# Vision tower, four layers: projection and 16-head attention of layers 0 and 2 put in one block, values placed six heads at a time

## The diff under test

- `project_attend` holds projection and attention of layer 0, and of layer 2, in one block. Its units go by halves of the columns: first everything for images 0 to 7, then for images 8 to 15. The first score step (layer 2) or the first two (layer 0) are issued between units; the exp of step 0 follows the last eviction. The second half of the units goes to banks 4 to 7.
- The key builds are shared anew, and wait for the units that they need. Layer 0: ScalarE 12 builds, VectorE 5, GpSimd 15 (before: 8, 5 and 19). Layer 2: ScalarE 4, VectorE 3, GpSimd 9 (before: 4, 2 and 10). GpSimd, not ScalarE, blanks `q_left`.
- The filler ahead of the first score steps goes, and two filler matmuls stand ahead of step 2.
- Values are written to scratch with a column of ones behind each head (16 x 17), and heads are put in classes of six (0 to 5, 6 to 11, 12 to 15), so that `v_bd` is filled by 6 transfers, not 32. The columns of q and k are permuted for it on the host. The latent attention takes this part of the change too, but keeps its separate projection block.

```diff
+SLOT_HEADS = (0, 6, 12, 1, 7, 13, 2, 8, 14, 3, 9, 15, 4, 10, 5, 11)
...
+        CLASS = HEADS // REP + 1
...
...
             def clear(pool):
-                pool.memset(v_bd[:, :, :, 0:HD], 0.0).then_inc(s_clear, 1)
-                pool.tensor_copy(v_bd[:, :, :, HD],
-                                 spread(const("vmask37"), "p (a h) -> p a h", [P, IMAGES, HEADS], a=1))\
-                    .then_inc(s_clear, 1)
-            def place(sp, heads):
-                src = v_dram[0:TOKENS, :].rearrange("(b j) (h d) -> j b h d", j=SEQ, h=HEADS)
-                sp.wait_ge(s_clear, 2)
...
+            def place(sp):
+                src = vh_dram[0:TOKENS, :].rearrange("(b j) n -> j b n", j=SEQ)
+                sp.wait_ge(s_clear, 1)
+                for r in range(REP):
+                    heads = min(CLASS, HEADS - CLASS * r)
+                    at, c0 = r * SEQ, r * CLASS * (HD + 1)
                     for j0, j1 in ((0, WIDE), (WIDE, SEQ)):
-                        sp.dma_start(v_bd[at + j0:at + j1, :, hd, 0:HD], src[j0:j1, :, hd, :]).then_inc(s_placed, 16)
+                        sp.dma_start(v_bd[at + j0:at + j1, :, r, 0:heads, :].rearrange("p b g d -> p b (g d)"),
+                                     src[j0:j1, :, c0:c0 + heads * (HD + 1)]).then_inc(s_placed, 16)
             return v_bd, s_clear, s_placed, clear, place
...
+            by_act = ((0, 0), (0, 1), (1, 0)) if second else ((1, 0),)
+            ON_DVE = (0, 0, 3, 2) if second else (3, 0, 0, 0)
+            BETWEEN = (0, 0, 0, 3) if second else (0, 3, 0, 3)
...
+            def act_probs(act, n):
+                act.wait_ge(s_shift, n + 1)
+                if n >= 2:
+                    act.wait_ge(s_pt, n - 1)
+                act.activation(probs[:, n % 2, :],
+                               shifted[:, n % 2, :, :].rearrange("p h j -> p (h j)"),
+                               ACT.Exp, scale=scale).then_inc(s_probs, 1)
...
+            def pe_scores(pe, n):
+                if n != REST:
+                    if upto(by_pool, bunch(n)):
+                        pe.wait_ge(s_kbd, upto(by_pool, bunch(n)))
+                    if upto(by_dve, bunch(n)):
+                        pe.wait_ge(s_kbd_v, upto(by_dve, bunch(n)))
+                    by_now = len([own for own in by_act if own[0] <= bunch(n)])
+                    if by_now:
+                        pe.wait_ge(s_kbd_a, QUAD * by_now)
+                    for name in QUERIES:
+                        made(pe, name, bunch(n) // 2)
...
+            def of_block(b, g):
+                out = ps[:, b, 0:REP * CLASS * (HD + 1)].rearrange("p (r g d) -> p r g d", r=REP, g=CLASS)
+                return out[:, 0:NR[g], g, :]
...
+            def pe_steps(pe, scored, blank, ahead=(0, 0, 2, 0, 0)):
+                for n in range(1, STEPS + 2):
+                    if scored <= n < STEPS:
+                        stay_awake(pe, ahead[n], 7)
+                        pe_scores(pe, n)
+                    if n == STEPS:
+                        pe.wait_ge(s_read, STEPS)
+                        pe.wait_ge(s_pfm, 2 * REST + 2)
+                        rest_values(pe, range(0, BLOCKS // 2))
+                    if 0 <= n - 1 < STEPS:
+                        e = n - 1
+                        if e == 0:
+                            blank(pe)
+                        if e >= 1:
+                            pe.wait_ge(s_pfm, 2 * e)
+                        if e < len(BETWEEN):
+                            stay_awake(pe, BETWEEN[e], 5)
...
+                        rest_values(pe, range(BLOCKS // 2, BLOCKS)).then_inc(s_av, 1)
+                    if 0 <= n - 3 < REST:
+                        pe_contexts(pe, n - 3)
...
+            def dve_keys(dve, n):
+                if by_dve[n]:
+                    for m in range(NMM):
+                        made(dve, KEYS[m], n // 2)
+                for b, m in by_dve[n]:
+                    key_build(dve, b, m).then_inc(s_kbd_v, 1)
...
+                                          ALU.subtract).then_inc(s_shift, 1)
+                        if n + 2 < BUNCHES:
+                            dve_keys(dve, n + 2)
...
+            def dve_first_keys(dve):
+                dve_keys(dve, 0)
+                dve_keys(dve, 1)
...
+        def project_attend(tag, layer, placed, ctx_fm, fms, biases, v_bias, then=None, mixing=None, v_fm=None, v_tm=None,
+                           mask=None, mask_op=None):
+            second = "eq" in fms
+            both = ("k", "ek", "q", "eq") if second else ("k", "q")
+            units = [("v", m, half) for m in range(KT) for half in range(2)] if second else []
+            units += [(name, m, half) for half in range(2) for name in both for m in range(KT)]
+            halfway = len(units) - len(both) * KT
+            upper = (4, 7, 5, 6, 4, 5, 7, 6) if second else (4, 5, 6, 7)
+            banks = [i % 4 if i < halfway else upper[i - halfway] for i in range(len(units))]
+            on_dve = [i % 2 == 1 and i < halfway for i in range(len(units))]
+            KEYS_AFTER = {8: ((0, 0),), 10: ((0, 1),), 13: ((1, 0),)} if second else {2: ((1, 0),)}
+            SCORES_AFTER = {13: 0, 17: 1} if second else {5: 0}
+            EXP_AFTER = 17 if second else 7
             with ExitStack() as st:
-                k_bd = sb(f"{tag}_k_bd", [P, IMAGES, NMM, KT, QUAD, SEQ], where=st)
-                if second:
-                    q_left = sb(f"{tag}_q_left", [P, NMM, KT, IMAGES * STRIDE], where=st)
-                    probs = sb(f"{tag}_probs", [P, 2, FULL], where=st)
-                else:
...
-                ON_DVE = (4, 1, 0, 0) if second else (2, 0, 0, 0)
-                by_act = ((2, 1), (3, 1)) if second else ((1, 0),)
-                AHEAD = (8, 4, 0, 0, 0) if second else (8, 6, 4, 0, 0)
-                BETWEEN = (0, 0, 0, 3) if second else (3, 3, 0, 3)
...
+                    def _(pe):
+                        pe.wait_ge(loaded[layer], 16)
+                        for i, (name, m, half) in enumerate(units):
+                            before = [j for j in range(i) if banks[j] == banks[i]]
+                            if before:
+                                evicted(pe, before[-1])
+                            elif i >= halfway and mixing is None:
+                                pe.wait_ge(s_vout, min(2 * (banks[i] - 3), TILES))
+                            elif i >= halfway:
+                                mixing["bank_free"](pe, banks[i])
+                            w = weight(f"{layer}_{name}")
+                            for k in range(KT):
+                                mm = pe.matmul(ps[:, banks[i], 0:HALF], w[:, k, m * P:(m + 1) * P],
+                                               x_fm[:, k, half * HALF:(half + 1) * HALF],
+                                               start=(k == 0), stop=(k == KT - 1))
+                            mm.then_inc(s_unit, 1)
+                            if mixing is not None and i == 3:
+                                pe.wait_ge(s_vout, TILES)
+                                pe.wait_ge(s_pads, 1)
+                            mixed("pe", pe, i)
+                            if i in SCORES_AFTER:
+                                att["pe_scores"](pe, SCORES_AFTER[i])
+                        def banks_4_to_7(pe):
+                            for i in range(len(units) - 4, len(units)):
+                                evicted(pe, i)
+                        att["pe_steps"](pe, len(SCORES_AFTER), banks_4_to_7)
+                    @block.vector
+                    def _(dve):
+                        dve.wait_ge(loaded["rows"], 16)
+                        for t in range(TILES):
+                            src = ps[:, 4 + t // 2, (t % 2) * D:(t % 2 + 1) * D]
+                            dve.tensor_tensor(v_tm[:, t, :, 0:HD], src.rearrange("p (h d) -> p h d", d=HD),
+                                              v_bias.rearrange("p (h d) -> p h d", d=HD), ALU.add).then_inc(s_vout, 1)
+                        for i in range(halfway + 1):
+                            if on_dve[i]:
+                                dst, src, bias = target(i)
+                                dve.wait_ge(s_unit, i + 1)
+                                dve.tensor_scalar(dst, src, bias, None, ALU.add).then_inc(s_done_v, 1)
+                            mixed("dve", dve, i)
+                        att["dve_first_keys"](dve)
+                        att["dve_steps"](dve)
+                    @block.scalar
+                    def _(act):
+                        for i in range(len(units)):
+                            if not on_dve[i]:
+                                dst, src, bias = target(i)
...
+                            if i == 4 if second else i == 2:
+                                act.preload_act_table(ACT.Exp)
+                            if i == EXP_AFTER:
+                                att["act_probs"](act, 0)
+                        act.wait_ge(s_pads, 3 if second else 1)
```

(132 more changed lines are left out.)

495 lines of the change are left out of this document (237 added, 258 removed).

## The computation

```python
attention of layer 0 (16 images of 37 tokens, 16 heads of 16):
  q, k, v = x @ Wq, x @ Wk, x @ Wv (+ biases);  eq, ek = x @ Weq, x @ Wek
  v = v + 0.3 * amp * (cos, sin of a phase) * (v @ mix, and its roll)       # per token and head
  scores = (q @ k^T + decay[i, j] * (eq @ ek^T)) / 4
  ctx = softmax(scores) @ v
  x = layernorm(ctx @ Wo + bo, ...)
attention of layer 2:
  scores = (q @ k^T) * log_sparse_mask / 4;  ctx = softmax(scores) @ v;  h = h + ctx @ Wo + bo
feed-forward part of layer 2, first half (latent attention):
  q, k, v from low-rank latents, half of each head rotated; causal mask
  ctx = softmax(q @ k^T / 4) @ v;  out = ctx @ Wo
every layer: such an attention and a mixture of experts, on tokens [16 x 37, 256] in float32
```

## Where the time went without the edit

| what | us |
|---|---|
| median of three runs | 751.5 (750.11 to 756.46) |
| span of the profiled execution | 760.1 |
| its layer 0: projection, attention | 41.5 to 68.3, 69.1 to 107.0 |
| its layer 2: projection, attention | 406.9 to 415.1, 416.5 to 445.0 |
| its latent attention of layer 2: projection, attention | 464.4 to 482.1, 483.0 to 509.1 |
| granted clock of TensorE, 69.1 to 84.9 and 84.9 to 107.0 | 0.94 and 0.89 of full |
| granted clock of TensorE, 406.9 to 445.0 | 1.00 of full |

### Profiler output for the unedited kernel

The page is one execution under the profiler, slowest core; times in us unless marked ns, Lnnn a source line. Parts: engine busy times, 40 slices in busy tenths (PEclk is TensorE's granted clock), DMA queues, the critical chain, the costliest instruction groups (busy, mean ns, idle before and its releaser), DMA issues. The chain is left out here.

```text
span 760.1 us, 19172 instructions
## 1 busy us (share of the span) xinstructions
PE 683.2 (90%) x7307; PEld 516.5 (68%) x7307; DVE 419.2 (55%) x1088; ACT 244.9 (32%) x577; POOL 267.3 (35%) x308
## 2 busy tenths in 40 slices
PE   7998789899888889989998898999998899889996
PEld 5776679744333768854476786786435678889996
DVE  4846657776665264767634755656792565612211
ACT  1034321145555033134512511434463162111110
POOL 2427532335553230144323434701462312243220
PEclk9999899999999999999999999999999999989999
DMA  9502239744443439565522256201563133937403
GB/s 354 245 1 50 21 117 389 265 120 133 140 141 102 149 85 409 204 207 179 169 92 50 22 206 230 22 5 37 169 221 113 54 35 119 366 102 283 157 26 106
DMA packets 77120, 112.03 MB, mean 147 GB/s; under 512 B 44070, under 2 KB 57575, under 8 KB 74087
## 3 DMA queue, kind: packets, MB, share of 16 engines
q1 hardware_dynamic: 66469, 88.26, 35.2%
q0 software_dynamic: 6144, 15.21, 6.5%
q10 hardware_dynamic: 4418, 7.33, 2.6%
HBM read 96.68 MB, written 14.11 MB: 146 GB/s over the span
## 5 line engine op out<-in xcount | busy, mean ns | idle before, releaser
L284 PE MATMUL ps<-const_sb 128*128 128x128 f32 x1210 | 155.7, 284 | 10.2 <-DMA const_sb<-in_consts 4.7
L284 PEld LDWEIGHTS ps<-const_sb 128*128 128x128 f32 x1210 | 146.8, 198 | 17.5 <-issue 12.1
L2073 PE MATMUL ps<-l_w,const_sb 128*32 (+1 forms) x236 | 98.0, 545 | 13.4 <-ACT const_sb L2161 9.0
L2073 PEld LDWEIGHTS ps<-l_w,const_sb 128*32 128x32 f32 (+1 forms) x236 | 26.8, 121 | 58.0 <-issue 54.3
L1064 PE MATMUL ps<-x_fm,w_sb 128*128 128x296 f32 x208 | 54.9, 415 | 4.8 <-PEq L241 4.4
L2115 PE MATMUL ps<-l_w,row_sb 128*32 (+1 forms) x214 | 55.7, 387 | 0.6 <-ACT row_sb L2189 0.6
L312 POOL TENSOR_TENSOR norm_r<-norm_ve,const_sb 128x2 f32<-128x2 f32 (+1 forms) x27 | 19.6, 725 | 92.4 <-DVE norm_ve L305 67.1
L1064 PEld LDWEIGHTS ps<-x_fm,w_sb 128*128 128x128 f32 x208 | 38.9, 190 | 18.2 <-issue 6.2
L2073 PE MATMUL ps<-w_sb,const_sb 128*64 128x512 f32 x104 | 49.2, 595 | 0.0
L420 ACT ACTIVATE x_fm<-ps 128x256 f32<-128x256 f32 x35 | 12.3, 383 | 106.8 <-PE ps L393 106.7
L1981 POOL DMA_INDIRECT l0e_y_scratch<-row_sb,l0e_rows_u x26 | 26.6, 1024 | 43.3 <-ACT row_sb L2208 41.4
(11 more groups left out here) (549 smaller groups left out, 1518.3 us busy)
## 6 DMA issues: line engine op xcount, KB each, us to landing
l_w<-in_l_experts SPq DMA_DIRECT2D x1, 8704.0 KB, 26.8
l_w<-in_l_experts SPq DMA_DIRECT2D x1, 8192.0 KB
expert_w<-in_l_experts SPq DMA_DIRECT2D x4, 2048.0 KB
l_more_w<-in_l_experts SPq DMA_DIRECT2D x4, 2048.0 KB
l1e_own_gu<-in_l_experts SPq DMA_DIRECT2D x11, 704.0 KB
w_sb<-in_l_biases SPq DMA_DIRECT2D x52, 128.0 KB
l_w<-in_l_experts SPq DMA_DIRECT2D x1, 6144.0 KB, 20.6
l2e_own_gu<-in_l_experts SPq DMA_DIRECT2D x11, 512.0 KB
```

Source lines behind the costliest of these rows:

```text
L284: pe.matmul(ps[:, bank, 0:P], ident, ident, start=True, stop=True)
L2073: mm = pe.matmul(to[c * R:(c + 1) * R, :], xg_fm[:, r % 2, k, c * R:(c + 1) * R], own_gu[:, c - 1, r % 2, c0:c0 + wide] if c else whole(wh ...
```

## Expected

The prediction took a chain of dependent steps, with no engine full, to set the end where the change acts. Savings of 8 + 4 + 0.5 = 12.5 us off 751.5 gave 739 us, range 732 to 746.

## Timing with the edit

New time over old: 0.984, so faster.

The kernel after takes 740.11 us (median of four runs, 738.47 to 741.85) against 753.8 us for the kernel before (750.11 to 756.46); the ratio is 0.984, with a 95% interval of 0.9807 to 0.9873. That is 1.3 to 1.9% faster. The 753.8 us are of four runs. Later executions of the kernel before had medians of 751.5 us (19 runs) and 750.1 us (7 runs), against which the gain is 11.4 and 10.0 us. The profiled execution is one of 738.47 us, with a span of 736.7 us.

A forecast was written before the change was run, and what follows sets the result against it.

The forecast's parts named there:

- Layer 0, 8 us forecast: Layer 0's projection and attention: score steps inside the projection and earlier keys were to save 8 us.
- the first transposes would start 7.4 us earlier: Layer 0: softmax runs under the last projection units, so transposes of probabilities start near 71.5 instead of 78.9.
- GpSimd's last keys: Layer 0: GpSimd, free from the mixing at 64.4, was to end 15 builds at 76.3 instead of 83.7.
- the step with the last tokens of all images: Layer 0: this step, which needs every key, opens 7.4 us earlier; its 6.1 us may fall a little.
- Layer 2, 4 us forecast: Layer 2: the first transposes were to start near 419 instead of 422.95, saving 4 us.
- The mis-sized term: Layer 2: score step 0 was to wait about 1.4 us inside the projection for VectorE's three late first keys.
- The latent attention, 0.5 us less forecast: Latent attention: one piece of filler less was to save about 0.5 us.
- The sum: Whole kernel: 8 + 4 + 0.5 = 12.5 us off 751.5, so 739 us.
- The strongest way to the other side: TensorE's clock drops from gaps and waits: 15 us lost against 12.5 gained, 754 us; slower by over 1% got 0.04.
- The placing: Layer 0: values must be there some 8 us earlier as well; 6 transfers for 32 should do that.

## Looking back

### Why the prediction was right, and where a step missed

**The main cause of the 1.6%.** The first softmax chain of each attention now runs on VectorE and ScalarE under TensorE's last projection units. Before, VectorE had little to do at the end of the projection (four evictions of 0.5 us in the 6.6 us up to the block's end in layer 0), and TensorE waited afterwards: 7.0 us in layer 0 for keys and exp, which are 1.5 us now. With the score steps issued behind the last unit instead, and all else of the change kept, the kernel took 749.3 us where the change takes 740.1 (ratio to the kernel before 0.9967 against 0.984): taking that place away costs some 9 of the 12 us, with what the granted clock loses by it. The parts don't add up, since others are needed too: putting keys and placing behind a block boundary as well gave 754.9 us, more than before the change.

**Layer 0, 8 us forecast: right in size, with two errors that cancel.** The prediction said that the first transposes would start 7.4 us earlier. They start 37.4 to 38.1 us into the layer before and 30.3 after: 7.1 to 7.8 us. It said that GpSimd's last keys would end 34.8 us into the layer; they end at 34.7. The layer shrinks from 65.5 and 66.9 us to 57.6 and 59.8: 7.5 us between the means. The errors are in the step with the last tokens of all images, which needs every key. It was to start 7.4 us earlier, as the keys do, and to get a little shorter. But before the change it had started 1.9 and 2.3 us behind the last key, so the keys were not what held it; now it starts right behind them, 9.5 us earlier. And it lasts 6.5 us, of which 1.8 is a wait that the profile gives no releaser for, against 6.1 and 5.1 before. From its start to the layer's end it is some 2 us longer than before, with 4.9 and 5.4 us of such waits where there were 1.3 and 3.1. So that some 8 us came out owes something to luck.

**Layer 2, 4 us forecast: right in mechanism, too small by 1 us.** The mis-sized term is a wait of 1.4 us for VectorE's three first key builds inside the projection, which fits builds of 0.94 us, as they were before. There was no wait: the three took 1.53 us together, and the score step followed the unit directly. The first transposes came 5.3 us earlier, and the layer shrinks from 38.3 and 37.9 us to 32.8 and 33.3, which is 5.1 us. VectorE and GpSimd in layer 2: two builds of VectorE in the kernel before, beside GpSimd's own builds, and three in the kernel after, of which all but the first run beside a memset on GpSimd:

```profile
416.51 1.87 DVE L773 TENSOR_TENSOR l2a_k_bd<-l_k_fm,const_sb 128x296 f32<-128x296 f32 x2 [0.83 <-PEq L1043]
416.50 1.56 POOL L773 TENSOR_TENSOR l2a_k_bd<-l_k_fm,const_sb 128x296 f32<-128x296 f32 x2 [5.30 <-POOLq L1043]
```

```profile
394.18 1.53 DVE L780 TENSOR_TENSOR l2a_k_bd<-l_k_fm,const_sb 128x296 f32<-128x296 f32 x3
393.94 0.69 POOL L780 TENSOR_TENSOR l2a_k_bd<-l_k_fm,const_sb 128x296 f32<-128x296 f32 x1
394.58 1.16 POOL L795 MEMSET row_sb<- 128x1280 f32 x1
```

A build is 0.94 us apiece in the first and 0.51 us in the second, where the one that starts beside GpSimd's build lasts 0.78 us and the two beside the memset 0.45 us each. By the Trainium skill, page "SBUF — State Buffer", section "SBUF: two separate sides", an operation of VectorE with two inputs in SBUF and one of GpSimd that reads SBUF exclude each other at a shared port pair. These rows agree with that rule, since a build has two such inputs and a memset reads nothing; no run isolates it.

**The latent attention, 0.5 us less forecast: missed.** It takes 48.8 and 49.8 us against 44.9 and 46.3, which is 3.7 us more. The step that failed took one piece of filler less as time saved: the transposes behind it wait for the exp (1.6 us now, 0.6 before), and start 24.97 us into the part before and after. The extra time comes behind the step with the last tokens, from waits without a releaser (1.0 and 2.0 us before, 3.1 and 4.2 after) and a lower clock after them. The waits are not shown to come from the new code: with that part's old code in the new kernel it still took 48.1 us, 3.6 of them such waits. The lower clock goes with the new code: 0.97 in this part in both traces, 1.00 in all three traces of the old code (two of the kernel before, one of that run), and without the waits the part is 45.6 us against 43.9 to 44.5. What places the waits is open; no run was made for it.

**The sum.** 12.5 us were forecast and 12.1 measured (1.6% of 753.8; interval 9.6 to 14.5), or 10.0 to 11.4 us against later runs of the kernel before (medians 751.5 and 750.1 us). The layers gave 7.5 + 5.1 = 12.6, the latent attention took 3.7 back in the traces, and the rest of the span varies by more than that between executions of the same kernel (596.2 and 611.3 us before, 597.6 and 602.1 after). So the closeness of the total owes something to chance. That layers 0 and 2 bring the gain doesn't: both are shorter in every trace of the change.

**The strongest way to the other side** was that waits and missing filler would drop the clock. In the kernel after it doesn't in layer 0 (granted 0.95 before, 1.00 after in the first trace, 0.95 in the second). In layer 2 it does, in a small way: 0.95 in both traces against 1.00 before, with 0.85 over the last 11 us. The last four groups there, two pairs of context transposes and two of filler, take 4.1 us where they took 2.7. So this side came true for a part of one layer, at an estimated 1.4 us, and not at the 15 us that would have undone the gain. Why the clock falls there was not tested. With the score steps behind the projection it fell further: 0.79 over 15 us of layer 0 and 0.86 over layer 2.

**The placing.** Six transfers for 32 were taken as enough to have the values there 8 us earlier, and not as a gain, and that is what the runs show. With 6 transfers for 32 but two blocks, the kernel took 754.9 us. With one block but 32 transfers, it took 759.1 us, with TensorE waiting 6.8, 5.6 and 5.4 us for values in the three attentions.

### What to carry to other kernels

Where a stage's first step is a chain over other engines, issue its first piece into the stage ahead, as soon as half of the inputs are there; ask which engines idle in that stage, for that is the time to be had. Check what else the earlier stage needs: here some 14 us of transfer issues, which nothing had waited for, would have eaten the gain and more. Filler in front of a matmul that waits for another engine cost nothing here, and taking it away saved nothing; layer 2 and the latent attention, which lost filler, then had the lower granted clock (0.95 and 0.97 against 1.00), which is not shown to come from it.

### What the runs showed of the hardware

- A late chain costs more than its first delay. With the score steps behind the projection the first transposes came 2.3 us later, the step with the last tokens 5.8 us later, and the layer ended 5.1 to 7.3 us later. The granted clock of TensorE was 0.79 of full over 70 to 85 us, with waits of 1.1 to 1.8 us on VectorE and ScalarE in that stretch and just ahead of it, where it was 1.00 in the kernel after; the same 1081 matmuls of the layer kept TensorE busy 54.5 us against 50.8 and 52.7.
- The issues on SyncE are most of what placing takes: 32 transfers of 68-byte pieces took 14.5 us to issue (0.45 us each), 6 transfers of up to 408-byte pieces 4.1 us (0.68 us each). With 32, TensorE went on 1.5 us after the last issue had ended.
- Dense runs of small matmuls (48 in 0.70 us, 128 in 2.25 us) are broken by waits of 0.2 to 2.0 us without a releaser in the profile. Their sum in layer 0 was 1.3 and 3.1 us in two executions of the kernel before and 4.9 and 5.4 us in two of the kernel after, and 1.0 to 3.6 us in the same code of the latent attention. They are not spread by chance alone: the step with the last tokens in layer 0 is 256 such matmuls, and in the five traces where it ran at a full granted clock it broke after 159 to 179 of them, for 0.5 to 1.8 us. In the three traces where it ran at 0.64 to 0.69 of full it had no break, and took 6.1 to 6.5 us, where the five took 5.1 to 6.5. The breaks are as large as a step of tuning, and their cause was not tested.
